# Cross-attention and feed-forward block: where the last sums, the down-projection of four tiles and the weighted values of eleven steps stand in TensorE's order

## The diff under test

Three edits, all of them in the order of instructions; none is added or taken away.

1. The last group's output moves in `PLACES` from behind tile 0 to behind tile 1. Its sums move from behind tile 0 to between the gate and the up products of tile 1, and ScalarE's copy of them to behind silu of tile 1. All four row blocks are scaled behind tile 2 and rounded behind tile 3, and the first tail piece O0 moves from ahead of tile 4 to ahead of tile 5, beside O2.
2. Where a tile follows a tail piece (tiles 5, 6, 7 and 10), `down(n - 2)` is issued ahead of the tile's gate and up products instead of behind them.
3. In a step without maxima, the weighted values of the step before stand between the third and the fourth score product instead of behind the fourth.

```diff
-        PLACES = [("tile", 0), ("output",)] + [("tile", n) for n in range(1, B * HT)]
-        for kind, j, before in (("O", 0, 4), ("O", 2, 5), ("W", 0, 6), ("W", 2, 7), ("N", 0, 10), ("N", 2, 10)):
+        PLACES = [("tile", 0), ("tile", 1), ("output",)] + [("tile", n) for n in range(2, B * HT)]
+        for kind, j, before in (("O", 0, 5), ("O", 2, 5), ("W", 0, 6), ("W", 2, 7), ("N", 0, 10), ("N", 2, 10)):
...
-        SCALE_AFTER, ROUND_AFTER = {1: (0, 1), 2: (2, 3)}, 2
+        SCALE_AFTER, ROUND_AFTER = {2: (0, 1, 2, 3)}, 3
...
-                        units = iter(units)
+                        with_maxima, units = bool(units), iter(units)
...
-                        scores(g, lc, (0,))
-                        next_unit()
-                        scores(g, lc, (1, 2))
-                        next_unit()
-                        scores(g, lc, (3,))
-                        if quad(g, lc) >= 1:
-                            weighted_values(*divmod(quad(g, lc) - 1, LC))
+                        if with_maxima:
+                            scores(g, lc, (0,))
...
+                        else:
+
+                            scores(g, lc, (0, 1, 2))
+                            weighted_values(*divmod(quad(g, lc) - 1, LC))
+                            scores(g, lc, (3,))
...
                     mm.then_inc(done, 1)
+                    if k == 0 and between:
+                        between()
...
-                    gate_up(n)
-                    if LAG <= n < B * HT - DEEP + LAG:
+                    after_tail = PLACES[p - 1][0] == "tail"
+                    if after_tail:
                         down(n - LAG)
-                    if n == 0:
-                        sums(G - 1)
+                    gate_up(n, between=(lambda: sums(G - 1)) if n == 1 else None)
+                    if LAG <= n < B * HT - DEEP + LAG and not after_tail:
+                        down(n - LAG)
...
                 if kind == "output":
-                    copy_out(G - 1, 1)
                     continue
...
                 act.activation(sg[i], ps[:, p % 2, :], ACT.Silu, scale=sgate[:, t:t + 1]).then_inc(silu_done, 1)
+                if n == 1:
+                    copy_out(G - 1, 1)
```

More of the change, by code:

```diff
@@ L868, in next_unit @@
                                 max_unit(*key[1:])
-                        scores(g, lc, (0,))
-                        next_unit()
-                        scores(g, lc, (1, 2))
-                        next_unit()
-                        scores(g, lc, (3,))
-                        if quad(g, lc) >= 1:
+                        if with_maxima:
+                            scores(g, lc, (0,))
+                            next_unit()
+                            scores(g, lc, (1, 2))
+                            next_unit()
+                            scores(g, lc, (3,))
+                            if quad(g, lc) >= 1:
+                                weighted_values(*divmod(quad(g, lc) - 1, LC))
+                        else:
+                            scores(g, lc, (0, 1, 2))
                             weighted_values(*divmod(quad(g, lc) - 1, LC))
+                            scores(g, lc, (3,))
                         if g >= 1 and lc == SUM_LC:
@@ L906, in take_place, with gate_up @@
                 return p % 2, 2 + p % 2
-            def gate_up(n):
+            def gate_up(n, between=None):
                 b, i = n // HT, n % 2
```

## The computation

```python
# attention, on layernorm(x)
q = w8a8(x, wq, bq)                       # both operands rounded to 8-bit steps
k, v = cond @ wk.T + bk, cond @ wv.T + bv
attn = softmax(q k^T / sqrt(32) + mask)   # per head, 512 x 1024
x = x + w8a8(attn @ v, wo, bo)            # a row's step comes from its largest value
# feed-forward, on layernorm(x)
h = silu(x @ Wgate.T) * (x @ Wup.T)       # Wgate, Wup, Wdown: 8-bit weights less 128, times scales
out = x + h @ Wdown.T
```

## Where the time went without the edit

| | us |
|---|---|
| three timed runs: median (lowest to highest) | 514.65 (513.08 to 515.75) |
| the profiled execution | 512.79 |
| its span, first to last instruction | 511.0 |
| TensorE busy | 470.5 (92%) |
| VectorE / ScalarE / GpSimd busy | 365.5 / 262.1 / 243.8 |
| granted TensorE clock, mean | 0.983 |

### Profiler output for the unedited kernel

One profiled execution on the slowest core, in us unless ns is written; L12 is line 12 of the kernel. 1 busy time (PEld: TensorE's weight loads), 2 busy tenths in 40 slices (PEclk: granted clock), 3 DMA queues, 4 the chain that ended last, 5 costly groups with the idle time before them and its releaser, 6 DMA issues.

```text
span 511.0 us, 6924 instructions
## 1 busy us (share of the span) xinstructions
PE 470.5 (92%) x2377; PEld 305.8 (60%) x2377; DVE 365.5 (72%) x482; ACT 262.1 (51%) x465; POOL 243.8 (48%) x134
## 2 busy tenths in 40 slices
PE   4999987799798999999999999998979999899996
PEld 3788765577544455454545454433358878788885
DVE  2889756588758878787878978779876468455235
ACT  3678765322166577575756597467624312322220
POOL 3003300901276879788787869796422212223220
PEclk9999997999989999999999999999989999999999
DMA  7898998993288907346180900030034333336412
GB/s 244 284 339 336 356 290 267 247 352 128 83 183 255 209 18 151 77 95 133 50 178 2 207 21 2 1 124 2 1 124 144 125 123 124 123 124 236 156 62 82
DMA packets 44388, 77.40 MB, mean 151 GB/s; under 512 B 5280, under 2 KB 13504, under 8 KB 44352
## 3 DMA queue, kind: packets, MB, share of 16 engines
q1 hardware_dynamic: 44352, 76.94, 51.2%
HBM read 57.95 MB, written 18.87 MB: 150 GB/s over the span
## 4 chain that ended last, share of the span: by engine, by line
PE 61%; DVE 15%; DMA 5%; issue 4%; ACT 2%; SPq 1%; POOL 1%; ACTq 0%; DVEq 0%; POOLq 0%
PE ps L811 8%; PE ps L781 8%; PE ps L833 8%; PE ps L918 8%; PE ps L919 8%; DVE neg_m L1369 5%; DVE p_sum L1518 5%; PE ps L942 4%; PE ps L941 4%; DMA q_lo_d<-kq_lo 3%; PE ps L730 3%; DMA q_st<-q_hi_d 2%; PE ps L741 2%; PE ps L655 2%; PE ps L656 2%
## 5 line engine op out<-in xcount | busy, mean ns | idle before, releaser
L1369 DVE TENSOR_REDUCE neg_m<-ps 128x1 f32<-128x1024 f32 x128 | 150.1, 1217 | 36.2 <-PE ps L781 36.1
L1119 ACT ACTIVATE p_t<-ps 128x512 f32<-128x512 f32 x256 | 137.2, 598 | 47.7 <-PE ps L811 40.6
L1693 POOL TENSOR_TENSOR p_sum<-p_sum,p_t 128x1024 f32<-128x1024 f32 x46 | 109.6, 2394 | 3.2 <-ACT p_t L1119 0.8
L811 PE MATMUL ps<-q_st,k_st 97*128 97x512 f32 x256 | 97.7, 429 | 5.8 <-ACT p_t L1119 5.7
L1693 POOL TENSOR_TENSOR p_sum<-p_t 128x1024 f32<-128x1024 f32 x30 | 72.0, 2404 | 49.9 <-ACT p_t L1119 39.6
L781 PE MATMUL ps<-k_st,q_st 96*128 96x512 f32 x256 | 82.6, 404 | 5.1 <-DVE mask_sb L1467 1.7
L811 PEld LDWEIGHTS ps<-q_st,k_st 97*128 97x128 f32 x256 | 47.7, 189 | 58.1 <-ACT p_t L1119 36.8
L918 PE MATMUL ps<-xt_hi,k_st 128*128 128x512 f32 x176 | 70.6, 401 | 1.4 <-DVE xt_lo L1475 1.4
L919 PE MATMUL ps<-xt_lo,k_st 128*128 128x512 f32 x176 | 69.7, 396 | 0.0
L1641 POOL TENSOR_TENSOR v_st<-v_st,bv_bc 128x512 f32<-128x512 f32 x16 | 20.1, 1281 | 102.7 <-DVE qin L1314 33.9
L833 PE MATMUL ps<-p_t,v_gr 128*32 128x512 f32 x512 | 68.9, 611 | 0.0
(11 more groups left out here) (138 smaller groups left out, 662.1 us busy)
## 6 DMA issues: line engine op xcount, KB each, us to landing
k_st<-k_hi_d SPq DMA_DIRECT2D x16, 512.0 KB, 6.7
mask_sb<-in_mask SPq DMA_DIRECT2D x3, 2048.0 KB, 10.2
w_int<-in_w_gate SPq DMA_DIRECT2D x22, 256.0 KB, 2.8
w_int<-in_w_up SPq DMA_DIRECT2D x22, 256.0 KB, 3.0
w_int<-in_w_down SPq DMA_DIRECT2D x22, 256.0 KB, 3.6
raw<-in_ctx_t SPq DMA_DIRECT2D x16, 256.0 KB, 5.4
k_hi_d<-kq_hi SPq DMA_DIRECT2D x16, 256.0 KB, 4.0
k_lo_d<-kq_lo SPq DMA_DIRECT2D x16, 256.0 KB, 4.6
```

The costliest lines, as they stand in the source:

```text
L811: mm = pe.matmul(ps[:, bank, :], k_st[g % SLOTS][0:rows, j, P * lc:P * lc + P], q_st[g % SLOTS][0:rows, j, :], start=True, stop=not with_mask)
L1119: act.activation(p_t[:, q % 4, j, :], ps[:, score_bank(lc, j), :], ACT.Exp).then_inc(exp_done, 1)
L1369: dve.tensor_reduce(neg_m[:, g % 2, nt, j:j + 1], ps[:, bank:bank + 2, :], AX_XY, ALU.max, negate=True).then_inc(max_read, 1)
L1693: pool.tensor_tensor(total, former, p_t[:, q % 4, hs, :], ALU.add).then_inc(added_pool, 1)
```

## Forecast, written ahead of the run

TensorE, busy 92% of the span, was taken as the bound, so edits gain only from its idle time or half clock. Attention 2.0, boundary 0.8 and down 1.4 sum to 4.2 us, from 513.9 to 509.7, range 506.2 to 513.2.

## Measured

Change in run time: -0.52%.

| | before | after |
|---|---|---|
| median of 20 runs each, us | 513.26 | 511.16 |
| lowest to highest | 511.88 to 516.38 | 508.14 to 515.05 |
| ratio after / before, 95% interval | | 0.9948 (0.9928 to 0.9968) |
| profiled execution / its span | 512.79 / 511.0 | 510.35 / 508.6 |

The change is worth 0.52% (0.32 to 0.72), 2.7 us (1.6 to 3.7); the two medians differ by 2.1, inside that interval. The time was forecast at 509.7 within 506.2 to 513.2; the gain was forecast at 4.2 us.

A forecast was written before the change was run, and what follows sets the result against it.

The forecast's parts named there:

- Plain steps: Attention steps without maxima or extra products, 6 of 11: closed loop stays 2.57 us, the wait only moves; gain 0.
- Steps with extra products: Attention, 5 of 11 steps: weighted values fill TensorE's wait, 0.3 us for three and 0.55 for two; gain 2.0 us.
- Down ahead of tile 10: Feed-forward: down 8 fills TensorE's 1.43 us wait ahead of tile 10; gain 1.4 us, bounds 0.5 and 1.5.
- Late next: nothing: After down moves ahead of tile 10, no new wait follows; TensorE is dense to the end.
- The boundary: Attention to feed-forward: one 2.84 us gap, tile 2 starts 2.99 earlier, less 2.2 for the clock; gain 0.8 us.
- The clock: Gap ahead of tile 1: clock falls to half, back 4.4 us after full products begin, costing 2.2 us.
- no half clock behind tile 0: Sign listed as showing the forecast wrong; it expected 3 to 5 us of half clock behind the gap.
- rival 1: Clock stays at full speed over the boundary gap: boundary gives 3.0, all 6.4, time 507.5 us; chance 0.19.
- rival 2: The attention gives nothing; only boundary and down count, 2.2 us, time 511.7; chance 0.20.
- rival 4: Slower: the late fourth score starves ScalarE in all 11 steps, 6.0 us over, time 519.9; chance 0.09.
- rival 3: Attention: weighted values follow a score at 0.24 instead of 0.43 us; 6.3 us in all, time 507.6; chance 0.06.

The follow-up runs named there:

- experiment 5: On the changed kernel, weighted values ahead of the third score product instead of the fourth in steps without maxima; 511.59 us, ratio 0.9943 to the kernel before.
- experiment 1: The kernel before the change, run again without any edit; 513.92 us, ratio 1.0018.
- experiment 3: Kernel before with only the down products moved ahead of the tile behind a tail piece; 511.75 us, ratio 0.9961.
- experiment 9: Kernel before with the down and weighted-values moves, without the move of the last group's output and sums; 510.72 us, ratio 0.9942.
- experiment 11: The changed kernel, all three edits, measured again; 510.51 us, ratio 0.994 to the kernel before.
- experiment 4: Kernel before with only the last group's output moved behind tile 1 and its sums between tile 1's gate and up; 516.17 us, ratio 1.0034.
- experiment 2: Kernel before with only the weighted values moved ahead of the fourth score product in the 11 steps without maxima; 511.95 us, ratio 0.9968.
- experiment 7: Changed kernel with VectorE's converts of tile 1's gate and up weights ahead of its last two adds; 506.29 us, ratio 0.986 to the kernel before.
- experiment 10: Kernel before with the down and weighted-values moves and tile 1's converts ahead of the last two adds, output and sums unmoved; 512.37 us, ratio 0.9966.

## Afterwards

### Why the prediction was right, and where its sizes were off

The sign held, and the time lies in the range. Part of the nearness is luck: the count started from 513.9, 0.6 above the median of 20 runs, so the time is off by 1.5 us where the gain between the medians is off by 2.1. By its own steps:

- **Plain steps, 0.** Right inside a group: 2.62 and 2.61 after against 2.60 in the same place before, and 2.67 with V one place further, near the 2.65 that the loop gives. The wait did not go, it moved to s2 as forecast. Not right at the start of group 7: the loop knew only the wait for the exponential three back, and the first score of a group waits for all of the group before. There 0.44 was lost (3.27 against 2.83), and with two scores behind V the wait grows from 0.78 to 1.04 (experiment 5).
- **Steps with extra products, 2.0.** The whole stretch measured 1.68 in the profile after, and 1.69 to 1.74 between experiment 1 and the other kernels that have this order of the values. From s0 to s0, steps 5 and 6 of group 6 gave 0.37 and 0.41, steps 3 and 4 of group 7 0.52 and 0.81, and steps 0 to 2 of group 7 together 0.08. So the term was about right in size; the 0.44 above, and 0.07 at the end, where the last values wait 0.69 for the exponential of the late fourth score, took the rest back.
- **Down ahead of tile 10, 1.4.** Measured 1.08 (experiment 3). What failed is "Late next: nothing": tile 7, and with it VectorE's work on the rows, comes 1.8 later, and the second N piece waits 0.36 for hf(9).
- **The boundary, 0.8.** This is the step that failed most. Its first half was right: one gap ahead of tile 1's gate (2.84 forecast, 3.04 measured), released by a convert, and sums, up products and transposes dense behind it. But its price was taken against the one profile that was there, where the clock was low for 6.8 us and the section took 16.50. The old order takes 14.58 at full clock and 15.35 to 15.38 at half clock for 3.4 us, the new one 13.84 and 15.44 to 15.47. Like against like the edit gives 0.7 or nothing, and experiments 9 and 11 show no difference in time. The list of waits of that profile had none ahead of tile 2 either; at full clock tile 2 of the old order waits 0.8 for its converts, which the half clock had hidden.
- **The clock.** It was taken to fall in the new order, for 4.4 us at a cost of 2.2. It fell in two profiles of the four that have the gap (3.09 and 3.07 us in experiments 4 and 11; not at 3.04 in the first profile after, nor at 2.67 in 5), for 3.4 us at a cost of 1.6, and in four of the six profiles with the old order. The first profile after thus showed one of the prediction's own signs of being wrong, no half clock behind tile 0. The forecast and rival 1 are both seen, on the same code, and neither order is shown to keep the clock better.

The sum with the measured sizes is 1.7 + 1.1 + (0 to 0.7) = 2.8 to 3.5, against the 2.7 timed (1.6 to 3.7). Of the rivals, 2 is out by experiment 2. 4 is out as a whole by the same experiment, though the late s3 does hold up the next score at one place, the start of group 7. 3, V at 0.24 behind a score, does not show; but where no score had to wait V does come closer than 0.43, at 0.32 to 0.33, as here in step 5 of group 6 after:

```profile
334.77 0.40 PE L811 MATMUL ps<-q_st,k_st 97*128 97x512 f32 x1
335.10 0.63 PE L833 MATMUL ps<-p_t,v_gr 128*32 128x512 f32 x3
```

In the plain steps with a wait at s2, V keeps its 0.43 behind it, so the loop is no shorter.

What stays open: how often the clock falls at the boundary in each order. Six or twelve executions of a kernel give a mean half-clock time with an error of 1 to 2 us, and one fall costs 0.8 to 1.9.

### What to carry to other kernels

A wait that moves is found by closing the loop: follow the product that waits through the engine that releases it and back round the buffers, and see whether the new order shortens that round trip or only enters it elsewhere. Do so for every form that the wait has in the code: the first score of a group waited for more than the others, and that cost about a fifth of what the move had won. Before pricing an edit against a section, ask whether that section ran at the clock it usually has; one profile is one draw. And where a gap remains, look at the order on the engine that releases it: the one moved line of experiment 7, worth 2.7 us on top of edit 1 and nothing that shows without it (experiment 10), was in the forecast's own arithmetic, which had the converts behind adds that only the sums needed.

### What the runs showed of the hardware that was not expected

- The same code at the same place had the clock at 1.2 GHz for 6.8 us, for 3.4 us or not at all in different executions. From 13 to 22 us of an execution of 510 are at half clock on average, and they go with most of the spread, 4 to 7 us between the runs of one kernel where there are 12 or more.
- A convert of integer weights on VectorE takes 0.42 us by itself, and 2.6 where an add of GpSimd that began just before runs beside it; it then ends 0.3 behind that add. Experiment 7, the first two converts of tile 0 and the add:

```profile
364.45 0.42 DVE L1511 TENSOR_SCALAR k_st<-w_int 128x512 fp32r<-128x512 int32 x1
```

```profile
364.79 2.60 DVE L1511 TENSOR_SCALAR k_st<-w_int 128x512 fp32r<-128x512 int32 x1
```

```profile
364.71 2.40 POOL L1703 TENSOR_TENSOR p_sum<-p_t 128x1024 f32<-128x1024 f32 x1 [4.99 <-ACT p_t L1128]
```

  The third convert does the same behind the next add (2.58). In the kernel before the three take 5.46 at this place, with GpSimd's adds beside them, and 1.09 without. So part of VectorE's delay ahead of tile 1 comes from here; moving GpSimd's adds away was not tried.
